# Another order for the last stage's work, and one exponential moved to GpSimd as a power

## The chip, the cores and the metric

The program runs on one core of one Trainium2 chip. The metric is device time in microseconds (us) of one execution; the kernel before takes 428.45 us (median of three runs, 428.07 to 429.23). Engines are named as in the profile: PE is TensorE's matmul side, DVE is VectorE, ACT is ScalarE, POOL is GpSimd.

## The reference

A small two-layer decoder on x of 4 x 256 x 128 and a context of the same shape. Six sublayers follow one another, each on a layer norm of x and added to x: a selective state space scan, a masked cross attention, a gated recurrent cell, causal attention with rotary positions, a correlation attention ("autocorrelation") and a mixture of experts. The change lies in the last two, for the second half of the batch:

```python
# correlation attention
corr = jnp.fft.irfft(jnp.fft.rfft(Q) * jnp.conj(jnp.fft.rfft(K)), n=Lv)
top_vals, top_idx = jax.lax.top_k(corr, k_top)            # k_top = 5
w = jax.nn.softmax(top_vals, axis=-1)
for i in range(k_top):                                    # t runs over the 8 channels of a head
    out = out + w[..., i, None] * take_along_axis(V, (t - top_idx[..., i]) % Dh)
# mixture of experts, E = 16, K = 4, hidden 64
g = sigmoid(xf @ gate_w.T)
topv, topi = jax.lax.top_k(g, K)
combine = zeros_like(g).at[arange(T)[:, None], topi].add(topv / sum(topv))
h = silu(xf @ e_win) * (xf @ e_vin) * combine.T[:, :, None]
out = silu(xf @ ws_in) * (xf @ vs_in) @ ws_out + h @ e_wout
```

## The kernel before

Every engine runs one in-order program, and semaphores connect them. PSUM's eight banks are two rings of four: one ring is read by ACT, the other by DVE. A matmul group may start only when the group four places earlier in its ring has been read.

The batch of four is worked in two pairs. For the correlation attention and the experts, `AORDER` (the causal attention's order) takes the first pair (p = 0) through the correlation attention, and `EORDER` (lines 406 to 412) takes the second pair (p = 1) through it while it places pair 0's expert products between its links. All engines walk the same list, `LORDER = AORDER + EORDER`, and each takes from a step its own part. So one list sets the order on PE, ACT, DVE and POOL at once.

The steps of `EORDER` and what each engine does in them:

- `rows5`, `turn5`, `queries`: the norm's rows on DVE (L1228), their transposes (PE L478), the query projection (PE L534), the copies out of PSUM on ACT (L968).
- `spectra`: PE takes the Fourier transform (L875), DVE multiplies it with the keys' spectrum in six instructions (L1547 to L1553).
- `delays`: PE transforms back (L884, L885), DVE finds the five largest values and their places (L1559, L1560), forms the differences to the largest (L1563, which raises `corr_diff`) and a one-hot table (L1566 to L1568).
- `weights`: ACT takes Exp of the differences (L1172, 128 partitions x 10), DVE turns them into a small block matrix (L1572 to L1578). ACT holds one table of functions at a time: the step brings an ACT_TABLE_LOAD for Exp, and the next Silu brings another.
- `mix` (PE L893, ACT L1179) and `out5` (PE L902, DVE L1236 and the statistics L1219 to L1222, POOL's root L1640 and L1641) write the layer's result to x.
- `rows6`, `turn6`, `logits` (PE L911, ACT L1183): the last norm and the gate's 16 logits.
- `choose`: 22 short dependent DVE instructions that pick four experts for every row (L1588 to L1606); `choice`: its result is transposed on PE (L929) and copied by DVE (L1610).
- `up` c: two matmul groups of 512 columns (PE L917, L919), Silu on ACT (L1190) and the product on DVE (L1615), for two experts, or for c = 8 the shared one. `weigh` c: PE spreads the experts' shares over the hidden rows (L923), DVE multiplies (L1621). `down`: the last product (L937) and the sum into x.

`up(0, c)`, `weigh(0, c)` and `choose(0, 0)` belong to pair 0, whose data are complete when `EORDER` begins. They are what PE can do while pair 1's chain is on another engine.

Of the kernel before, what the change touches and what calls it, by code (L numbers as in the profile page):

```python
# [5 lines left out]

# [1 line left out]

# [9 lines left out]
ALU = mybir.AluOpType  # L20
# [3 lines left out]
P = 128  # L24
# [18 lines left out]
TOPC = 5  # L43
# [49 lines left out]
def decoder(nc, io):  # L93
    ctx = ExitStack()
    with ctx:
        def sb(name, shape, dt=F32):
            return ctx.enter_context(nc.sbuf_tensor(name, shape, dt))[:]

        def sem(name):
            return ctx.enter_context(nc.semaphore(name))  # L100
# [5 lines left out]
        def pbank(uses, key, n=512):  # L106

            b = uses.first + uses.number[key] % 4
            return ps[:, b * 512:b * 512 + n]

        def two_banks(uses, first, second):

            assert uses.number[second] == uses.number[first] + 1
            b = uses.first + uses.number[first] % 4
            if uses.number[first] % 4 < 3:
                return [(ps[:, b * 512:(b + 2) * 512].rearrange("p (g n) -> p g n", g=2), slice(0, 2))]
            return [(pbank(uses, key).unsqueeze(1), slice(k, k + 1)) for k, key in enumerate((first, second))]
# [17 lines left out]
        rstd = sb("rstd", [P, 7, NT])  # L135
        rtmp = sb("rtmp", [P, 7, NT])
        half = sb("half", [P, 64])

# [114 lines left out]
        top, tope, delta, delf, roll = [a.f32(B * 8).rearrange("p (b n) -> p b n", b=B) for _ in range(5)]  # L255
# [85 lines left out]
        for n in range(B * XH + 9):  # L341
            b, h = n // XH, n % XH
# [38 lines left out]
        for n in range(4 * B + 5):  # L381
            u, b, i = n + LAG, n // 4, n % 4
# [20 lines left out]
            if 12 <= n < 19:  # L403
                AORDER.append((("turn5", "spectra", "weights", "out5", "rows6", "turn6", "logits")[n - 12], 0, 0))

        EORDER = [("rows5", 1, 0), ("up", 0, 8), ("turn5", 1, 0), ("up", 0, 0), ("queries", 1, 0), ("up", 0, 1), ("choose", 0, 0), ("spectra", 1, 0)]
        EORDER += [("up", 0, 2), ("delays", 1, 0), ("up", 0, 3), ("weights", 1, 0), ("up", 0, 4), ("choice", 0, 0), ("mix", 1, 0), ("up", 0, 5)]
        EORDER += [("out5", 1, 0), ("up", 0, 6), ("weigh", 0, 0), ("rows6", 1, 0), ("up", 0, 7)] + [("weigh", 0, c) for c in (1, 2, 3)]
        EORDER += [("turn6", 1, 0)] + [("weigh", 0, c) for c in (4, 5, 6, 7)] + [("logits", 1, 0), ("up", 1, 8), ("choose", 1, 0), ("down", 0, 0)]
        EORDER += [("up", 1, 0), ("down", 0, 1), ("up", 1, 1), ("choice", 1, 0), ("up", 1, 2)]  # L410
        EORDER += [step for c in range(3, 8) for step in (("weigh", 1, c - 3), ("up", 1, c))]
        EORDER += [("weigh", 1, c) for c in (5, 6, 7)] + [("down", 1, 2), ("down", 1, 3)]
        LORDER = AORDER + EORDER
# [9 lines left out]
        def sums_key(b, i):  # L423

            n = 4 * b + i + 2 * LAG
            return ("row", *rows_of(n, 0)[1]) if n < 4 * B else ("aback", b, i)

        def columns_of(n, gp):

            n -= LAG  # L430
            return [(n // 4, n % 4, g) for g in (2 - 2 * gp, 3 - 2 * gp)] if n >= 0 else []
# [11 lines left out]
        place_zero, prod_ready, mbd_ready, corr_diff, corr_exp = sem("place_zero"), sem("prod_ready"), sem("mbd_ready"), sem("corr_diff"), sem("corr_exp")  # L443
# [499 lines left out]
        def _(act):  # L943
# [9 lines left out]
            def full(key):  # L953

                act.wait_ge(act_full, for_act.number[key] + 1)

            def vec_bank_full(key):

                act.wait_ge(vec_full, for_vec.number[key] + 1)
# [5 lines left out]
            def copy_out(key, dst, src, scale=1.0):  # L965

                full(key)
                act.activation(dst, src, ACT.Copy, scale=scale).then_inc(act_free, 1)  # L968
# [166 lines left out]
            for kind, b, i in LORDER:  # L1135
                p, c, pair = b, i, (2 * b, 2 * b + 1)
                n = 4 * b + i
                if kind == "stack":
                    copy_out(("st2", b, i), qst[:, 1, 2 * i:2 * i + 2, b * S:(b + 1) * S],
                             pbank(for_act, ("st2", b, i)).rearrange("p (j q) -> p j q", j=2))  # L1140
                elif kind == "scores" and columns_of(b, i):
                    first, second = [("col", *key) for key in columns_of(b, i)]
                    full(second)
                    for scores, of in two_banks(for_act, first, second):
                        g = first[3] + of.start
                        act.activation(pT1[:, (b - LAG) % 3, g:g + of.stop - of.start, :], scores[:, :, 0:3 * P], ACT.Exp, scale=1.0 / 11.3125)\  # L1146
                           .then_inc(act_free, of.stop - of.start)
                elif kind == "pv":
                    if n >= 2:
                        vec_bank_full(sums_key((n - 2) // 4, (n - 2) % 4))  # L1150
                    copy_out(("apv", b, i), oc1[:, n % 2, :], pbank(for_act, ("apv", b, i), 256))
                elif kind == "turn":
                    if b >= 2:
                        vec_bank_full(("out4", b - 2))
                    copy_out(("oT1", b), oT1[:, b % 2, :], pbank(for_act, ("oT1", b), 256))
                elif kind == "lead":
                    lead(b, i)
                elif kind == "av":
                    attn_values(b)
                elif kind == "st":  # L1160
                    spread(b, i)
                elif kind == "corr_vo":
                    corr_vo(b)
                elif kind in ("turn4", "turn5", "turn6"):
                    for b in pair:
                        copy_uT(int(kind[-1]), b)
                elif kind == "queries":
                    for b in pair:
                        corr_rows("q", b)
                elif kind == "weights":  # L1170
                    act.wait_ge(corr_diff, p + 1)
                    act.activation(tope[:, 2 * p:2 * p + 2, 0:TOPC], delta[:, 2 * p:2 * p + 2, 0:TOPC], ACT.Exp).then_inc(corr_exp, 1)  # L1172
                elif kind == "mix":
                    full(("mix", p))
                    if p == 0:
                        act.wait_ge(place_zero, 1)
                    mix = pbank(for_act, ("mix", p), 256).rearrange("p (b t g) -> p b t g", b=2, t=2)
                    for hf in range(2):
                        last = act.activation(place[:, 2 * p:2 * p + 2, :, hf, hf::2], mix, ACT.Copy)  # L1179
                    last.then_inc(act_free, 1)  # L1180
                elif kind == "logits":
                    full(("gl", p))
                    act.activation(gex[:, 4 * p:4 * p + 4, :], pbank(for_act, ("gl", p), 4 * E).rearrange("p (t e) -> p t e", t=4), ACT.Exp,  # L1183
                                   scale=-1.0).then_inc(act_free, 1)
                elif kind == "up":
                    key = ("hin", p, c)
                    full(key)
                    if len(used) >= 2:
                        vec_bank_read(used[-2])
                    act.activation(sil[:, len(used) % 2, :], pbank(for_act, key), ACT.Silu).then_inc(act_free, 1)  # L1190
                    used.append(("vin", p, c))
# [436 lines left out]
        def _(pool):  # L1628
            steps = 0

            def after(ins):

                nonlocal steps
                steps += 1
                ins.then_inc(pool_step, 1)
                pool.wait_ge(pool_step, steps)
# [18 lines left out]
                pool.tensor_tensor(rnk[:, s, tile, :], ssq[:, s, tile, :], half[:, 0:XH], ALU.pow).then_inc(rnk_ready, 1)  # L1655

            after(pool.memset(half[:], -0.5))
            for b in range(B):
                norm_root(0, b)
            for b in range(B):  # L1660
# [26 lines left out]
            for kind, b, i in LORDER:  # L1687
                if kind == "lead":
                    pool.wait_ge(lead_ready, 3 + i)
                    pool.tensor_tensor(qh[:, i, 1, 512:1024], rot[:, i, 0, :], qh[:, i, 0, 512:1024], ALU.subtract).then_inc(rest_ready, 1)  # L1690
                elif kind == "out":
                    norm_root(5, b)
                    if b == 0:
                        after(pool.memset(place, 0.0))
                        pool.sem_inc(place_zero, 1)
                        after(pool.memset(gpad[:, :, E:PADE], -1.0))
                        after(pool.memset(gfind[:, :, TOPE:8], -1.0))
                        pool.sem_inc(gpad_set, 1)
                elif kind == "out5":
                    norm_root(6, 2 * b)  # L1700
                    norm_root(6, 2 * b + 1)
# [128 lines left out]
```

## Time and profile before

| what | value |
|---|---|
| median of three runs | 428.45 us (428.07 to 429.23) |
| profiled execution, its own time | 426.56 us |
| its span, first to last instruction | 424.8 us |
| PE busy | 364.2 us, 86% of the span |
| DVE busy | 252.1 us, 59% |
| ACT busy | 221.9 us, 52% |
| POOL busy | 93.7 us, 22% |
| mean granted TensorE clock | 0.956 |
| share of PE in the chain that ended last | 63% |
| share of DVE, ACT, POOL in that chain | 17%, 11%, 3% |

The span is what the trace covers; the execution's own time is 1.76 us more than it. The chain that ended last is followed back from the last instruction to whatever released each step, so its shares say where the time was decided, and busy shares say only how much an engine had to do. `EORDER` runs from about 350 us to the end of the span.

### The profile page before, as it was taken

How to read it: one execution, taken by the hardware profiler on the slowest of the kernel's cores; microseconds unless marked ns; L12 is line 12 of the kernel's file. 1: busy time of each engine (PE TensorE's matmuls, PEld its weight loads, DVE VectorE, ACT ScalarE, POOL GpSimd, SP SyncE). 2: the span in 40 equal slices, each digit the busy share in tenths (PEclk: the TensorE clock that was granted, in tenths of full speed). 3: DMA queues.
4: the chain of work that ended last, by engine and by line, in shares of the span. 5: the costliest groups of instructions: out<-in, count | busy, mean ns of one | idle time of the engine just before them, and what ended most of it. 6: DMA issues, size and time to landing. Idle time of an engine off the chain costs nothing.

```text
span 424.8 us, 8337 instructions
## 1 busy us (share of the span) xinstructions
PE 364.2 (86%) x3250; PEld 225.4 (53%) x3250; DVE 252.1 (59%) x659; ACT 221.9 (52%) x415; POOL 93.7 (22%) x147
## 2 busy tenths in 40 slices
PE   0887966989988999899989898898879789699997
PEld 0644533756655655656657645444546465346637
DVE  2788766296666626543534466847782555778352
ACT  1497553695765685576534643586663423243220
POOL 3300067403637453070102110200200020010000
PEclk9999888899999999999999998999996888899999
DMA  8300000000001200000004000000000000000000
GB/s 294 134 1 2 0 0 2 1 0 2 2 2 46 109 2 2 2 1 2 3 2 168 0 2 1 2 3 3 2 3 3 2 0 0 0 2 0 26 0 25
DMA packets 4789, 8.99 MB, mean 21 GB/s; under 512 B 400, under 2 KB 3600, under 8 KB 4368
## 3 DMA queue, kind: packets, MB, share of 16 engines
q1 hardware_dynamic: 4752, 8.48, 5.7%
q8 instruction: 26, 0.43, 0.4%
q14 instruction: 11, 0.09, 0.1%
HBM read 7.95 MB, written 0.52 MB: 20 GB/s over the span
## 4 chain that ended last, share of the span: by engine, by line
PE 63%; DVE 17%; ACT 11%; issue 3%; POOL 3%; DMA 2%; SPq 0%; DVEq 0%; ACTq 0%
PE ps L525 5%; PE ps L651 5%; PE ps L917 4%; PE ps L500 4%; PE ps L937 4%; PE ps L663 4%; PE ps L919 3%; ACT regA L1146 2%; DMA cx<-in_ctx 2%; PE ps L569 2%; PE ps L674 2%; DVE regA L1515 2%; PE ps L730 2%; ACT regB L1090 2%; PE ps L488 2%
## 5 line engine op out<-in xcount | busy, mean ns | idle before, releaser
L1090 ACT ACTIVATE regA<-ps,shift,rnk 128x256 f32<-128x256 f32 x80 | 38.2, 575 | 9.4 <-PE ps L651 9.4
L1655 POOL TENSOR_TENSOR rnk<-ssq,half 128x8 f32<-128x8 f32 x24 | 40.6, 1691 | 2.0
L1515 DVE TENSOR_REDUCE regA<-ps 128x6 f32<-128x768 f32 (+1 forms) x36 | 30.6, 863 | 14.4 <-PE ps L806 14.3
L1146 ACT ACTIVATE regA<-ps 128x768 f32<-128x768 f32 (+1 forms) x40 | 25.9, 681 | 19.2 <-PE ps L810 19.0
L1640 POOL TENSOR_SCALAR rtmp<-mv 128x2 f32<-128x2 f32 x24 | 6.1, 253 | 132.1 <-DVE mv L1222 131.9
L1190 ACT ACTIVATE regA<-ps 128x512 f32<-128x512 f32 x18 | 10.7, 597 | 37.8 <-PE ps L917 37.7
L968 ACT ACTIVATE regA<-ps 128x256 f32<-128x256 f32 (+2 forms) x44 | 20.9, 504 | 14.0 <-PE ps L835 10.4
L1090 ACT ACTIVATE regB<-ps,shift,rnk 128x256 f32<-128x256 f32 x48 | 23.3, 576 | 2.9 <-PE ps L651 2.8
L1615 DVE TENSOR_TENSOR regA<-regA,ps 128x512 f32<-128x512 f32 x18 | 12.4, 686 | 15.0 <-PE ps L919 13.2
L917 PE MATMUL ps<-uT,regB 128*128 128x512 f32 x36 | 21.0, 667 | 0.0
L478 PE MATMUL ps<-w_k,urow 128*128 128x128 f32 x40 | 8.4, 323 | 14.7 <-DVE urow L1228 14.5
L1228 DVE TENSOR_SCALAR urow<-x,mv,rstd 128x128 f32<-128x128 f32 x48 | 13.6, 340 | 10.7 <-POOL rstd L1680 6.2
L919 PE MATMUL ps<-uT,regB 128*128 128x512 f32 x36 | 19.4, 623 | 0.0
L1402 DVE RECIPROCAL regA<-ps 128x256 f32<-128x256 f32 x8 | 14.1, 1758 | 9.0 <-PE ps L663 9.0
L651 PE MATMUL ps<-regA,regB 64*128 64x256 f32 x128 | 19.1, 419 | 0.0
L651 PE MATMUL ps<-regA 64*128 64x256 f32 x128 | 17.2, 386 | 2.2 <-ACT regB L994 1.5
L1236 DVE TENSOR_TENSOR x<-x,ps 128x256 f32<-128x256 f32 x16 | 6.7, 416 | 20.5 <-PE ps L937 9.5
L500 PE MATMUL ps<-w_x,uT 128*128 128x512 f32 x32 | 17.2, 670 | 1.7 <-DVE uT L1394 1.7
L1641 POOL TENSOR_TENSOR rstd<-rtmp,half 128x2 f32<-128x2 f32 x24 | 17.3, 721 | 2.0
L968 ACT ACTIVATE regB<-ps 128x512 f32<-128x512 f32 (+1 forms) x25 | 11.8, 499 | 10.8 <-PE ps L551 4.8
L937 PEld LDWEIGHTS ps<-regB,regA 128*128 128x128 f32 x144 | 16.5, 192 | 1.5 <-issue 1.0
L1289 DVE TENSOR_TENSOR regA<-ps,regA 128x256 f32<-128x256 f32 x16 | 6.8, 422 | 17.1 <-PE ps L525 13.4
(296 smaller groups left out, 909.4 us busy)
## 6 DMA issues: line engine op xcount, KB each, us to landing
regB<-in_e SPq DMA_DIRECT2D x1, 1736.0 KB, 6.7
w_x<-in_xw SPq DMA_DIRECT2D x1, 1219.0 KB, 10.8
w_k<-in_k SPq DMA_DIRECT2D x1, 1157.0 KB, 6.2
regA<-in_h SPq DMA_DIRECT2D x1, 544.0 KB, 6.1
w_m<-in_m SPq DMA_DIRECT2D x1, 530.0 KB, 7.0
w_f<-in_f SPq DMA_DIRECT2D x1, 514.5 KB, 9.0
x<-in_x SPq DMA_DIRECT2D x1, 512.0 KB, 3.9
cx<-in_ctx SPq DMA_DIRECT2D x1, 512.0 KB, 8.3
```

Of the source, the lines that this page charges most:

```text
L500: pe.matmul(t, (uT[0] if s else cnT)[:, tile // 2, tile % 2 * P:(tile % 2 + 1) * P], w, start=True, stop=True)\
L525: last = pe.matmul(t[32 * g:32 * g + 32, :], of[:, at:at + 32], pT[4 * c + g][:, kt, :], start=(kt == 0), stop=(kt == 3))
L651: last = pe.matmul(banks[r][:, kt % 2 * 256:(kt % 2 + 1) * 256], keys[rows, :], qT[rows, c, at:at + S], start=True, stop=True)
L917: pe.matmul(t, w1, uT[0][:, 2 * p:2 * p + 2, :], start=True, stop=True).then_inc(act_full, 1)
L919: pe.matmul(t, w3, uT[0][:, 2 * p:2 * p + 2, :], start=True, stop=True).then_inc(vec_full, 1)
L937: last = pe.matmul(t[:, hf * P:(hf + 1) * P], hid[:, k, at:at + P], G["w_out"][:, k * P:(k + 1) * P], start=(k == 8), stop=(k == 7))
L968: act.activation(dst, src, ACT.Copy, scale=scale).then_inc(act_free, 1)
L1090: last = act.activation(pT[n % XH][:, 2 * v + kt, :], scores[:, kt, :], ACT.Exp, bias=shift[:, 1:2], scale=rnk[:, v, 2 * b + kt, n % XH:n ...
L1146: act.activation(pT1[:, (b - LAG) % 3, g:g + of.stop - of.start, :], scores[:, :, 0:3 * P], ACT.Exp, scale=1.0 / 11.3125)\
L1515: last = vec.tensor_reduce(mx[:, b % 2, i, heads, :], scores[:, :, 0:3 * P].rearrange("p g (m k) -> p g m k", m=3), AX.X, ALU.max)
L1641: pool.tensor_tensor(dst, tmp, half[:, 0:n], ALU.pow).then_inc(done, 1)
L1655: pool.tensor_tensor(rnk[:, s, tile, :], ssq[:, s, tile, :], half[:, 0:XH], ALU.pow).then_inc(rnk_ready, 1)
```

## The change

Three things are edited. `EORDER` is another list of the same steps. `choose(0, 0)` and `choice(0, 0)` come earlier, the `weigh` steps of pair 0 are spread out instead of standing together near the end, and `weights`, `mix` follow each other with nothing between. On line 1170 of the kernel before, ACT's part of the step `weights` is left out for pair 1. POOL takes it instead: it raises e to the differences, element by element, with a tile `euler` filled with 2.71828 at the program's start. The semaphore `corr_exp`, on which DVE waits, is then raised by POOL.

```diff
+        euler = sb("euler", [P, 2 * TOPC])
...
-        EORDER = [("rows5", 1, 0), ("up", 0, 8), ("turn5", 1, 0), ("up", 0, 0), ("queries", 1, 0), ("up", 0, 1), ("choose", 0, 0), ("spectra", 1, 0)]
...
+        EORDER = [("rows5", 1, 0), ("choose", 0, 0), ("up", 0, 8), ("turn5", 1, 0), ("up", 0, 0), ("queries", 1, 0), ("up", 0, 1), ("spectra", 1, 0)]
...
-                elif kind == "weights":
-                    act.wait_ge(corr_diff, p + 1)
+                elif kind == "weights" and p == 0:
+                    act.wait_ge(corr_diff, 1)
                     act.activation(tope[:, 2 * p:2 * p + 2, 0:TOPC], delta[:, 2 * p:2 * p + 2, 0:TOPC], ACT.Exp).then_inc(corr_exp, 1)
...
             after(pool.memset(half[:], -0.5))
+            after(pool.memset(euler, math.e))
...
+                elif kind == "weights" and b == 1:
+                    pool.wait_ge(corr_diff, 2)
+                    pool.tensor_tensor(tope[:, 2:4, 0:TOPC], euler.rearrange("p (b n) -> p b n", b=2), delta[:, 2:4, 0:TOPC], ALU.pow).then_inc(corr_exp, 1)
```

What the list does is seen in the engines' programs. Lines of the changed kernel are numbered two higher than before in what follows (L917 becomes L919, L919 becomes L921, and so on).

PE, from `up(0, 2)` on, before: L917 and L919 are an `up`, L884 and L885 are `delays`, L929 is `choice(0)`, L893 is `mix(1)`.

```order
L917 MATMUL ps<-uT,regB 128x512
L919 MATMUL ps<-uT,regB 128x512
L884 MATMUL ps<-w_k,w_m 128x256
L885 MATMUL ps<-w_k,w_m 128x256
L884 MATMUL ps<-w_k,w_m 128x256
L885 MATMUL ps<-w_k,w_m 128x256
L917 MATMUL ps<-uT,regB 128x512
L919 MATMUL ps<-uT,regB 128x512
L917 MATMUL ps<-uT,regB 128x512
L919 MATMUL ps<-uT,regB 128x512
L929 MATMUL ps<-regA 48x128 x4
L893 MATMUL ps<-w_k,w_f 128x128 x2
```

The same stretch of PE now, from `choice(0)` (L931) over `delays` (L886, L887), `up(0, 3)`, `weigh(0, 0)` (L925), `up(0, 4)`, `up(0, 5)` and `weigh(0, 1)` to `mix(1)` (L895):

```order
L931 MATMUL ps<-regA 48x128 x4
L886 MATMUL ps<-w_k,w_m 128x256
L887 MATMUL ps<-w_k,w_m 128x256
...
L919 MATMUL ps<-uT,regB 128x512
L921 MATMUL ps<-uT,regB 128x512
L925 MATMUL ps<-regA 128x512
L919 MATMUL ps<-uT,regB 128x512
L921 MATMUL ps<-uT,regB 128x512
L919 MATMUL ps<-uT,regB 128x512
L921 MATMUL ps<-uT,regB 128x512
L925 MATMUL ps<-regA 128x512
L895 MATMUL ps<-w_k,w_f 128x128 x2
```

`choice(0)` has moved from behind `delays` to ahead of it. Between `delays` and `mix(1)` stood two ups and the choice; now three ups and two `weigh` stand there.

DVE, before, from the one-hot table (L1568) over the product of `up(0, 3)` (L1615) through the five parts of `weights(1)`:

```order
L1568 TENSOR_TENSOR w_x<-w_f,w_k 128x80
L1615 TENSOR_TENSOR regA<-regA,ps 128x512
L1572 TENSOR_REDUCE w_x<-w_f 128x2
L1573 RECIPROCAL w_x<-w_x 128x2
L1574 TENSOR_TENSOR w_x<-w_x,w_f 128x80
L1575 TENSOR_REDUCE w_f<-w_x 128x16
L1576 TENSOR_TENSOR w_f<-w_f,w_x 128x16
L1578 TENSOR_TENSOR w_f<-w_f,w_k 128x128 x2
```

The same now; L1617 is an up's product, L1623 a `weigh`'s:

```order
L1570 TENSOR_TENSOR w_x<-w_f,w_k 128x80
L1617 TENSOR_TENSOR regA<-regA,ps 128x512
L1623 TENSOR_TENSOR regA<-regA,ps 128x512
L1617 TENSOR_TENSOR regA<-regA,ps 128x512 x2
L1623 TENSOR_TENSOR regA<-regA,ps 128x512
L1574 TENSOR_REDUCE w_x<-w_f 128x2
L1575 RECIPROCAL w_x<-w_x 128x2
L1576 TENSOR_TENSOR w_x<-w_x,w_f 128x80
L1577 TENSOR_REDUCE w_f<-w_x 128x16
L1578 TENSOR_TENSOR w_f<-w_f,w_x 128x16
L1580 TENSOR_TENSOR w_f<-w_f,w_k 128x128 x2
```

Where one product stood ahead of `weights(1)` on DVE, five do.

PE at the last norm, before: behind `up(0, 7)` come `weigh(0, 1..3)`, `turn6` (L478), four more `weigh`, the logits (L911) and the shared expert's up.

```order
L923 MATMUL ps<-regA 128x512 x3
L478 MATMUL ps<-w_k,urow 128x128 x4
L923 MATMUL ps<-regA 128x512 x4
L911 MATMUL ps<-regB,uT 128x16 x4
L917 MATMUL ps<-uT,regB 128x512
L919 MATMUL ps<-uT,regB 128x512
L937 MATMUL ps<-regB,regA 128x128 x18
```

The same now:

```order
L925 MATMUL ps<-regA 128x512 x4
L480 MATMUL ps<-w_k,urow 128x128 x4
L925 MATMUL ps<-regA 128x512
L913 MATMUL ps<-regB,uT 128x16 x4
L939 MATMUL ps<-regB,regA 128x128 x36
```

Three of the four `weigh` behind `turn6` have gone ahead of it or further up, and both `down` of pair 0 follow the logits directly. On DVE `rows6` stood ahead of `weigh(0, 1)`; it now stands behind `weigh(0, 3)` to `weigh(0, 5)`.

## Rows read from the trace of the kernel before

**Rows 1.** The page, 40 slices: granted TensorE clock in tenths.

```profile
PEclk9999888899999999999999998999996888899999
```

**Rows 2.** Chain of waits, 350 to 374 us: start, us, engine and line.

```profile
359.12 0.20 DVE regA L1588
...
362.96 0.20 DVE regA L1606
...
370.68 1.28 ACT L1172
```

**Rows 3.** Timeline of PE: start, us, line, shapes, count, idle before it and its releaser.

```profile
358.32 1.89 PE L875 MATMUL ps<-cx,w_k 128*128 128x256 f32 x8
360.04 1.02 PE L917 MATMUL ps<-uT,regB 128*128 128x512 f32 x2
...
365.80 0.67 PE L884 MATMUL ps<-w_k,w_m 128*128 128x256 f32 x2 [3.88 <-DVE w_m L1553]
...
371.01 1.02 PE L917 MATMUL ps<-uT,regB 128*128 128x512 f32 x2
...
373.85 0.71 PE L893 MATMUL ps<-w_k,w_f 128*128 128x128 f32 x4 [0.62 <-DVE w_f L1578]
...
387.87 4.18 PE L937 MATMUL ps<-regB,regA 128*128 128x128 f32 x36
391.89 1.02 PE L917 MATMUL ps<-uT,regB 128*128 128x512 f32 x2
...
399.44 0.40 PE L929 MATMUL ps<-regA 128*48 128x128 bf16 x4
...
401.69 0.39 PE L923 MATMUL ps<-regA 48*128 48x512 bf16 x1
```

**Rows 4.** Timeline of DVE, the same columns.

```profile
352.88 0.60 DVE L1228 TENSOR_SCALAR urow<-x,mv,rstd 128x128 f32<-128x128 f32 x2 [0.65 <-POOL rstd L1641]
...
363.07 0.42 DVE L1547 TENSOR_TENSOR cnT<-ps,regB 128x256 f32<-128x256 f32 x1
...
368.36 0.43 DVE L1559 MAX8 w_f<-ps 128x8 f32<-128x256 f32 x1 [2.11 <-PE ps L885]
...
370.23 0.17 DVE L1563 TENSOR_TENSOR w_f<-w_f 128x10 f32<-128x10 f32 x1
...
370.73 0.24 DVE L1568 TENSOR_TENSOR w_x<-w_f,w_k 128x80 f32<-128x80 f32 x1
...
372.22 0.17 DVE L1572 TENSOR_REDUCE w_x<-w_f 128x2 f32<-128x10 f32 x1 [0.26 <-ACT w_f L1172]
...
382.84 4.26 DVE L1621 TENSOR_TENSOR regA<-regA,ps 128x512 f32<-128x512 f32 x7
```

**Rows 5.** Groups of POOL's instructions by form: busy us, mean ns.

```profile
L1655 POOL TENSOR_TENSOR rnk<-ssq,half 128x8 f32<-128x8 f32 x24 | 40.6, 1691 | 2.0
L1641 POOL TENSOR_TENSOR rstd<-rtmp,half 128x2 f32<-128x2 f32 x24 | 17.3, 721 | 2.0
```

**Rows 6.** Stretches: length, busy us (instructions) of PE, PEld, DVE, ACT, POOL; clock, DMA.

```profile
315.70:319.20 3.50, 1.59 (x26) 0.86 (x20) 3.36 (x11) 2.20 (x5) 0.94 (x2) 1.00 0.00 0
319.40:326.00 6.60, 6.60 (x49) 4.43 (x46) 0.53 (x3) 3.37 (x6) 0.00 (x0) 0.50 0.02 5
329.10:332.90 3.80, 2.71 (x28) 1.84 (x28) 1.93 (x8) 0.85 (x2) 0.00 (x0) 1.00 0.00 0
333.00:336.30 3.30, 1.41 (x30) 0.63 (x22) 2.99 (x15) 1.85 (x4) 0.00 (x0) 1.00 0.00 0
336.40:343.10 6.70, 6.57 (x42) 5.38 (x46) 2.04 (x10) 1.75 (x4) 0.81 (x2) 0.50 0.01 2
346.60:350.00 3.40, 2.49 (x19) 1.92 (x18) 0.92 (x5) 1.82 (x5) 0.25 (x1) 1.00 0.00 0
350.00:353.40 3.40, 3.40 (x7) 1.51 (x6) 2.17 (x9) 1.44 (x2) 0.93 (x2) 0.50 0.00 0
...
367.10:370.40 3.30, 3.30 (x7) 1.76 (x6) 1.94 (x8) 0.33 (x1) 0.00 (x0) 0.50 0.00 0
```

More of the change, by code:

```diff
@@ L9 @@
+import math
 from contextlib import ExitStack
@@ L404, in decoder @@
                 AORDER.append((("turn5", "spectra", "weights", "out5", "rows6", "turn6", "logits")[n - 12], 0, 0))
-        EORDER = [("rows5", 1, 0), ("up", 0, 8), ("turn5", 1, 0), ("up", 0, 0), ("queries", 1, 0), ("up", 0, 1), ("choose", 0, 0), ("spectra", 1, 0)]
[L407 to L410, printed above, removed]
+        EORDER = [("rows5", 1, 0), ("choose", 0, 0), ("up", 0, 8), ("turn5", 1, 0), ("up", 0, 0), ("queries", 1, 0), ("up", 0, 1), ("spectra", 1, 0)]
+        EORDER += [("up", 0, 2), ("choice", 0, 0), ("delays", 1, 0), ("up", 0, 3), ("weigh", 0, 0), ("up", 0, 4), ("up", 0, 5), ("weigh", 0, 1)]
+        EORDER += [("weights", 1, 0), ("mix", 1, 0), ("up", 0, 6), ("weigh", 0, 2), ("out5", 1, 0), ("up", 0, 7)] + [("weigh", 0, c) for c in (3, 4, 5)]
+        EORDER += [("rows6", 1, 0), ("weigh", 0, 6), ("turn6", 1, 0), ("weigh", 0, 7), ("logits", 1, 0), ("choose", 1, 0)]
+        EORDER += [("down", 0, 0), ("down", 0, 1), ("up", 1, 8), ("choice", 1, 0), ("up", 1, 0), ("up", 1, 1), ("up", 1, 2)]
         EORDER += [step for c in range(3, 8) for step in (("weigh", 1, c - 3), ("up", 1, c))]
```

## The prediction, made before the changed kernel ran

> **What bounds the kernel now.** I read the page's line of the clock first: full in most slices, 6 and 8 tenths where the causal attention ends and the last stage begins [rows 1]. Then the chain of waits from 350 us on, the timelines of PE and DVE over the same stretch, and last the stretches that show the clock beside PE's busy time. PE is busy from 350 us to the end but for a few places, so in this stage time is PE's own work, its waits, and the time it runs at half clock. The waits: 3.88 us ahead of `delays`, where DVE is in `choose` and the spectrum product follows it [rows 2 to 4]; 0.62 us ahead of `mix` [rows 3]; and 0.45 us in two small ones among the `weigh` steps that I read in the same timeline. Together 4.95 us. The clock fell once after 360 us, from 367.1 to 370.4 [rows 6]: `delays` and `up(0, 3)` took 371.01 - 365.80 = 5.21 us [rows 3], where at full clock they cost 1.72 each (the transform of equal size ran from 358.32 to 360.04, an up is four of the 512-column instructions and the two before `down` and after show 0.86 a pair). One such fall costs 5.21 - 3.44 = 1.77 us of PE time.
>
> **The change, walked along PE at full clock.** Everything up to 360.04 us stands on PE as before. I keep the trace's times as the start and end with `up(1, 2)`, whose last instruction is followed by `weigh` at 401.69 [rows 3]; behind it the two programs are the same.
>
> `choose(0)` moves to 353.5 on DVE, where the rows of the norm end [rows 4]. It lasts 363.16 - 359.12 = 4.04 us [rows 2] and ends at 357.5. Queued behind it on DVE are the products of `up(0, 8)` and `up(0, 0)`, 0.61 us each (4.26 for seven [rows 4]), and ACT's Silu of `up(0, 1)` waits for the first. They are done by 358.7 and the third by 359.4, ahead of the transform's end at 360.2, and each ring slot they hold is asked for later than that. So this part costs PE nothing; the cover is up to 1 us wide.
>
> The spectrum product then starts with the transform's end, 358.32 + 1.89 = 360.21, instead of 363.07 [rows 3, 4]. From its start to `delays` on PE took 365.80 - 363.07 = 2.73 us, so `delays` starts at 363.0. PE has `up(0, 2)` to 361.8 and `choice(0)` to 362.2. **Wait 1: 0.8 us** instead of 3.88.
>
> `delays` ends at 364.7, `up(0, 3)` at 366.4, `weigh(0, 0)`, `up(0, 4)`, `up(0, 5)`, `weigh(0, 1)` at 370.7. A bf16 step between two ups costs 401.69 - 399.44 - 1.72 = 0.53 us [rows 3]. On DVE the search starts at 364.9; the differences are there 370.40 - 368.36 = 2.04 us later, at 366.95, and the one-hot table 370.97 - 368.36 = 2.61 us later, at 367.5 [rows 4]. Then five products stand ahead of `weights`. Two run at once, to 368.7; the product of `up(0, 5)` cannot start before that up's end at 370.4, and it and `weigh(0, 1)` take 1.2 us, to 371.7. Only then come the parts of `weights`: from L1572 to `mix` on PE took 373.85 - 372.22 = 1.63 us [rows 3, 4]. `mix` starts at 373.3, while PE ran dry at 370.7. **Wait 2: 2.6 us** instead of 0.62. The order takes away the cover that it had filled in.
>
> The removed Exp and its table load (1.28 us at 370.68 in the chain [rows 2]) and the reload for Silu behind it do not pay here: the power on POOL has from 366.95 to 371.7. No row shows a power with e as base. The nearest are powers of 8 and 2 elements a partition at 1.691 and 0.721 us [rows 5]; they grow by 0.16 us an element, so 10 cost 2.0 us. That is the value I take. If a base of e and an unconstrained exponent cost twice that, 4.0, it still ends ahead of 371.7; if it costs next to nothing, nothing is won. Behind it in POOL's queue wait only the roots of `out5`, eight microseconds later. The memset of `euler` at the start stands ahead of a root that waits for x anyway: nothing, or 0.1 us.
>
> `mix` to 373.9, `up(0, 6)` and `weigh(0, 2)` to 376.1, `out5` 1.8 to 377.9, `up(0, 7)` to 379.6, four `weigh` at 0.3 to 380.85. On DVE the product of `up(0, 7)` and three `weigh` run from 379.7 to 382.1; `rows6` stands behind them, and its first half takes 0.55 (0.60 for two [rows 4]). POOL's root is ready at 380.3. `turn6` starts at 382.75. **Wait 3: 1.9 us**, and 0.6 us more between the two halves of `turn6` and ahead of the logits, which wait for ACT's copy. Before, `rows6` was early and three `weigh` covered it. The logits end at 385.0; both `down` take 391.89 - 387.87 = 4.02 us each [rows 3], which covers `choose(1)` (4.04 us plus the exponential, done by 390); then `up(1, 8)`, `choice(1)` with its 0.53, and three ups: 400.5.
>
> So at full clock the walk ends 1.2 us ahead of 401.7. In waits that is 0.8 + 2.6 + 1.9 + 0.6 = 5.9 against 4.95, 1.0 us more, less the one fall of 1.77 us that the walk leaves out; the rest, 0.4, is bf16 steps that now end in a wait, where their 0.2 us tail costs nothing.
>
> **The clock is the larger term.** In this trace the clock stood at 0.50 from 319.4 after a stretch with PE busy 1.59 of 3.50 us, and from 336.4 after 1.41 of 3.30 [rows 6], where PE waited in one piece for 1.8 and 2.1 us. It also fell at 350.0 after 346.6 to 350.0, PE busy 2.49 of 3.40 [rows 6], a stretch of transposes, 16-column logits and three small waits. It did not fall after 329.1 to 332.9, with a wait of 1.1 us. Wait 2 is longer than those before two falls. Wait 3 is as long, and `turn6`, `weigh` and the logits behind it are the mixture of 346.6 to 350.0. So two falls are likelier than one, each followed by work that PE must do at 0.50: `up(0, 6)` to `out5`, and the first `down`. At 1.77 each, 3.5 us; I take off 0.4 because half-clock time may reach into a wait. -1.2 + 3.5 - 0.4 = **+1.9 us**. The profiled execution would go from 426.56 to 428.5; it lies 1.9 us below the median of the runs, and I carry the difference to that median: 428.45 + 1.9 = 430.35, **430.3 us**.
>
> A page of the Trainium skill speaks against this: "TensorE: Matmul & The Clock Gate", section "HAM oscillation — how this bites in real kernels", has as its rule that single long idle gaps must be avoided to keep the clock high. By that rule the change, whose longest gap is 2.6 us in place of 3.88, would lose the fall and get none. The trace disagrees: falls after waits of 1.8 and 2.1 us stand in it.
>
> **The rivals.**
> - *The clock holds* (that rule as a mechanism here): waits of 2.6 and 1.9 us cause no fall. 428.45 - 1.2 = 427.3. For it: a wait of 1.1 us left the clock alone. Against: the three falls above. 0.13.
> - *One fall*: 428.45 - 1.2 + 1.77 = 429.0. For it: the fall at 319.4 needed one wait, and the same waits need not fall alike in every execution. 0.23.
> - *DVE drains faster than I walk it*, so waits 2 and 3 shrink by 1 us together and the clock holds: 426.3, faster. Against: the durations are this trace's own. 0.10.
> - *The power is the bound*, slower: `weights` on DVE waits for POOL instead of following the product of `weigh(0, 1)`. It decides from 371.7 - 366.95 = 4.7 us on. At 8 us, four times my value, wait 2 grows by 3.3: 430.3 + 3.3 = 433.6. 0.05.
> - The change does what it says with certainty for the table loads: they are gone from the program. That they bounded anything is what the walk denies.
>
> **The numbers.** My forecast of two falls (or three, 1.4 us more) has 0.49. A measurement of this kernel can tell about 0.3%, 1.3 us, from no change. Slower: 0.49 + 0.05, and a small part of *one fall*, 0.02: 0.56. The same: 0.21 of *one fall* and 0.09 of *the clock holds*: 0.30. Faster: 0.10 and 0.04: 0.14. The range: from *the clock holds*, 427.3, to three falls, 430.3 + 1.4 = 431.7, widened a little for the power: 427.2 to 432.0. The likeliest case alone has 429.4 to 431.8.
>
> **What would show it.** PE's wait ahead of `delays` is 0.8 us, the clock over it 1.00. Ahead of `mix` PE waits 2.6 us, released by DVE's L1580, and POOL's power ended before DVE's L1574 began. Ahead of `turn6` 1.9 us, released by DVE's rows. The stretches behind these two waits show 0.50 for 3.4 us each. ACT has two table loads fewer. I am wrong if the waits are there and the clock stays at 1.00, or if DVE reaches `weights` before 371 us.

## The result: 2.0 us slower, and the profile after

The changed kernel takes 428.85 us (median of 20 executions, 426.70 to 430.29), the kernel before 426.83 us (median of 20, 423.93 to 429.23). The ratio is 1.0054 with a 95% interval of 1.003 to 1.0077: slower by 0.3 to 0.8%. The profiled execution took 427.84 us with a span of 426.1, against 426.56 and 424.8 before. The ratios, here and below, are estimated from all the executions of both kernels, so they are not exactly the quotients of the medians.

PE's timeline of the changed kernel, from `up(0, 2)` (L919, L921) over the three waits to the first `weigh` behind `up(1, 2)`; the last bracket is the idle time before a row and who ended it:

```profile
357.90 1.02 PE L919 MATMUL ps<-uT,regB 128*128 128x512 f32 x2
...
360.83 0.67 PE L886 MATMUL ps<-w_k,w_m 128*128 128x256 f32 x2 [0.72 <-DVE w_m L1555]
...
371.32 0.81 PE L895 MATMUL ps<-w_k,w_f 128*128 128x128 f32 x4 [2.54 <-DVE w_f L1580]
371.92 1.92 PE L919 MATMUL ps<-uT,regB 128*128 128x512 f32 x2
...
382.56 1.20 PE L480 MATMUL ps<-w_k,urow 128*128 128x128 f32 x4 [1.85 <-DVE urow L1230]
383.69 0.60 PE L925 MATMUL ps<-regA 48*128 48x512 bf16 x1
384.23 1.89 PE L913 MATMUL ps<-regB,uT 128*128 128x16 f32 x8
...
402.96 0.39 PE L925 MATMUL ps<-regA 48*128 48x512 bf16 x1
```

Before, the same stretch ran from 360.04 to 401.69 [rows 3], 41.65 us. It now runs from 357.90 to 402.96, 45.06 us: 3.4 us more. Ahead of `delays` the wait fell from 3.88 [rows 3] to 0.72 us; ahead of `mix` it grew from 0.62 [rows 3] to 2.54; ahead of `turn6` 1.85 us are new. The clock over that stretch (length; busy us and instructions of PE, PEld, DVE, ACT, POOL; granted clock; DMA):

```profile
361.00:368.80 7.80, 7.78 (x22) 3.62 (x21) 5.34 (x16) 1.79 (x3) 1.96 (x1) 1.00 0.00 0
368.80:371.30 2.50, 0.00 (x0) 0.00 (x0) 2.33 (x9) 0.00 (x0) 0.00 (x0) 1.00 0.00 0
371.80:375.20 3.40, 3.40 (x7) 1.14 (x5) 0.00 (x0) 1.27 (x3) 0.00 (x0) 0.50 0.02 5
375.30:380.70 5.40, 5.28 (x26) 2.85 (x25) 4.68 (x14) 0.60 (x1) 1.86 (x4) 1.00 0.00 2
380.70:382.00 1.30, 0.01 (x1) 0.00 (x0) 1.30 (x4) 0.00 (x0) 0.00 (x0) 1.00 0.00 0
382.10:385.40 3.30, 2.84 (x11) 1.85 (x11) 2.19 (x6) 1.97 (x3) 0.00 (x0) 0.50 0.00 0
385.50:388.80 3.30, 3.30 (x16) 3.30 (x17) 2.22 (x18) 1.51 (x2) 0.00 (x0) 0.50 0.00 0
```

Two falls (stretches at half the clock) stand in it. The first lies behind the wait for `mix`, where the up pair that takes 0.86 us at full clock takes 1.7 (L919 from 371.92). The second covers 382.0 to 388.9: `turn6`, the logits, and the start of `down`. That is some 10.2 us at half clock where 3.4 stood before [rows 6].

Who let PE wait for `mix` is read from DVE's and POOL's timelines of the changed kernel:

```profile
368.50 0.69 DVE L1617 TENSOR_TENSOR regA<-regA,ps 128x512 f32<-128x512 f32 x1 [1.03 <-PE ps L921]
369.11 0.68 DVE L1623 TENSOR_TENSOR regA<-regA,ps 128x512 f32<-128x512 f32 x1
369.71 0.15 DVE L1574 TENSOR_REDUCE w_x<-w_f 128x2 f32<-128x10 f32 x1
```

```profile
364.96 1.96 POOL L1704 TENSOR_TENSOR w_f<-euler,w_f 128x10 f32<-128x10 f32 x1 [14.31 <-DVE w_f L1565]
```

The power ends at 366.92. DVE begins `weights` only at 369.71, without a gap behind the two products of `up(0, 5)` and `weigh(0, 1)`, and the first of those waited 1.03 us for PE. So PE waits for DVE, which waited for PE: the steps that should cover the chain (`up(0, 5)` and `weigh(0, 1)`) stand ahead of it on DVE too.

One caution on this pair of profiles. The spans differ by 1.3 us although the stretch differs by 3.4. The rest lies ahead of it, in steps that are the same on PE in both: `up(0, 2)` started 2.14 us earlier in the changed kernel's execution. From 315 to 345 us the mean clock was 0.77 before and 0.89 after.

```profile
315.00:345.00 30.00, 24.88 (x268) 16.84 (x254) 14.89 (x58) 11.04 (x22) 2.80 (x6) 0.77 0.01 2
```

```profile
315.00:345.00 30.00, 24.17 (x282) 16.27 (x281) 17.31 (x67) 11.60 (x24) 3.74 (x8) 0.89 0.01 2
```

The first row is the kernel before, the second the changed one. Falls differ between executions of one program: in 32 executions of the kernel before on one chip, the three fastest (424.2 to 424.3 us) had a mean granted clock of 0.964 and the three slowest (428.4 to 428.9 us) one of 0.948. The 20 executions of each kernel here spread over 5.3 us (before) and 3.6 us (changed). 0.948 is the lowest value that either kernel shows; 13 of the 20 executions of the changed kernel had it, and 10 of 60 of the kernel before.

### The profile page after: what moved, and what is told of

It reads as the page before. It is cut to its first block, busy times and chain, and to the rows that moved or that the text cites. A ratio compares the mean times of both kernels' runs of the same rounds, so it can differ in the third digit from the quotient of the medians.

```text
span 426.1 us, 8336 instructions
## 1 busy us (share of the span) xinstructions
PE 365.7 (86%) x3250; PEld 226.5 (53%) x3250; DVE 252.7 (59%) x659; ACT 219.1 (51%) x412; POOL 95.6 (22%) x149
## 4 chain that ended last, share of the span: by engine, by line
PE 67%; DVE 14%; ACT 10%; issue 3%; POOL 3%; DMA 2%; SPq 0%; DVEq 0%; ACTq 0%
PE ps L527 5%; PE ps L653 5%; PE ps L939 4%; PE ps L919 4%; PE ps L502 4%; PE ps L921 4%; PE ps L665 4%; PE ps L571 3%; PE ps L490 2%; ACT regA L1148 2%; DMA cx<-in_ctx 2%; PE ps L676 2%; DVE regA L1517 2%; PE ps L732 2%; ACT regB L1092 2%
## 5 line engine op out<-in xcount | busy, mean ns | idle before, releaser
L480 PE MATMUL ps<-w_k,urow 128*128 128x128 f32 x40 | 9.3, 352 | 16.5 <-DVE urow L1230 16.3
L1617 DVE TENSOR_TENSOR regA<-regA,ps 128x512 f32<-128x512 f32 x18 | 12.3, 686 | 15.1 <-PE ps L921 14.9
L919 PE MATMUL ps<-uT,regB 128*128 128x512 f32 x36 | 20.9, 665 | 0.0
L921 PE MATMUL ps<-uT,regB 128*128 128x512 f32 x36 | 19.9, 638 | 0.0
L653 PE MATMUL ps<-regA,regB 64*128 64x256 f32 x128 | 18.1, 402 | 0.0
L939 PE MATMUL ps<-regB,regA 128*128 128x128 f32 x144 | 18.0, 290 | 0.0
L939 PEld LDWEIGHTS ps<-regB,regA 128*128 128x128 f32 x144 | 17.7, 205 | 0.5 <-DVE regA L1617 0.5
```

The lines of the kernel that those rows point to most:

```text
L653: last = pe.matmul(banks[r][:, kt % 2 * 256:(kt % 2 + 1) * 256], keys[rows, :], qT[rows, c, at:at + S], start=True, stop=True)
L919: pe.matmul(t, w1, uT[0][:, 2 * p:2 * p + 2, :], start=True, stop=True).then_inc(act_full, 1)
L921: pe.matmul(t, w3, uT[0][:, 2 * p:2 * p + 2, :], start=True, stop=True).then_inc(vec_full, 1)
L939: last = pe.matmul(t[:, hf * P:(hf + 1) * P], hid[:, k, at:at + P], G["w_out"][:, k * P:(k + 1) * P], start=(k == 8), stop=(k == 7))
```

## The experiments

Theory A: two new waits cost about what the removed one gave, and the clock's falls behind them are the larger term. Rivals: B, only the waits cost; C, the power on GpSimd costs. The table has the median, the median of the kernel before as it ran beside it on the same chip, the ratio of the two with its interval, the stretch from the start of `up(0, 2)` to the first `weigh` of pair 1, and the half-clock time in it, from one profile. The runs were made on several chips, so medians are compared through the kernel before beside them.

| kernel | median us | before beside it, us | ratio to before | stretch us | half clock in it, us |
|---|---|---|---|---|---|
| before | 426.83 | 426.83 | 1 | 41.65 | 3.4 |
| changed | 428.85 | 426.83 | 1.0054 (1.003 to 1.0077) | 45.06 | 10.2 |
| e1, changed, waits filled | 424.77 | 425.43 | 0.9981 (0.9961 to 1.0002) | 40.98 | 0 |
| e2, before, power alone | 425.72 | 425.43 | 1.0011 (0.9978 to 1.0044) | 41.84 | 3.4 |
| e3, before, order alone | 428.17 | 425.43 | 1.0068 (1.0046 to 1.009) | 45.12 | 10.2 |
| e4, changed, `weights` earlier | 424.15 | 425.43 | 0.9970 (0.9945 to 0.9996) | 41.07 | 6.8 |
| e5, changed, `rows6` earlier | 423.71 | 425.54 | 0.9978 (0.9946 to 1.0011) | 40.88 | 3.4 |
| e6, e4 and e5 together | 421.88 | 425.54 | 0.9898 (0.9852 to 0.9944) | 38.52 | 3.4 |
| e7, before, `choose` early | 420.97 | 425.54 | 0.9888 (0.984 to 0.9935) | 40.97 | 6.8 |
| e8, e6 with idle products | 418.38 | 425.54 | 0.9816 (0.9772 to 0.986) | 36.89 | 0 |
| e9, more of them | 417.72 | 426.33 | 0.9827 (0.9771 to 0.9883) | 37.44 | 0 |
| e10, e7 with idle products | 418.76 | 426.33 | 0.9830 (0.9781 to 0.9879) | 38.13 | 0 |
| e11, before with idle products | 420.48 | 426.33 | 0.9898 (0.9838 to 0.9957) | 40.97 | 0 |

**e1, waits filled.** PE gets idle work where it would wait: the PSUM bank of the next step is taken first, products that nobody reads are written to it, and the step's own first product overwrites it.

```diff
+            def filler(t, n):
+                for _ in range(n):
+                    pe.matmul(t, KB["ident"], KB["expand"][:, 0:512], start=True, stop=True)
...
                 t = act_bank(("uT", k, b))
+                if (k, b) == (6, 2):
+                    filler(t, 8)
+                pe.wait_ge(ln6_rows if k == 6 else ln_rows, norm_count(k, b))
...
                     t = act_bank(("mix", p))
+                    if p == 1:
+                        filler(t, 10)
+                    pe.wait_ge(mbd_ready, p + 1)
```

> The changed kernel with idle work in two waits: 10 bf16 products of 512 columns (0.21 us each) ahead of mix and 8 ahead of turn6, into the PSUM bank that the next step overwrites. Theory A (the two waits let the clock fall, and the falls are the larger term): the wait ahead of mix shrinks to about 0.4 us, nothing else starts earlier, but the clock holds 1.00 behind it and mostly behind turn6; 2 to 3.5 us less than the changed kernel, 0 to 1.5 us less than the kernel before. Rival B (only the waits themselves cost): the same time as the changed kernel within 0.5 us, about 2 us more than before.

Measured: 0.7% under the changed kernel by the two ratios, 4.08 us in the stretch. In the profile (PE's timeline; L478 is the idle product) `mix` waits for the same DVE instruction as before, and starts as late as it did:

```profile
371.64 2.33 PE L478 MATMUL ps<-regA 128*128 128x512 bf16 x10
374.24 0.71 PE L904 MATMUL ps<-w_k,w_f 128*128 128x128 f32 x4 [0.27 <-DVE w_f L1589]
...
381.87 1.90 PE L478 MATMUL ps<-regA 128*128 128x512 bf16 x8
383.78 0.44 PE L487 MATMUL ps<-w_k,urow 128*128 128x128 f32 x2
```

```profile
374.30:381.80 7.50, 7.38 (x33) 3.92 (x33) 4.55 (x14) 1.87 (x4) 1.86 (x4) 1.00 0.02 3
381.80:385.20 3.40, 3.14 (x14) 1.19 (x13) 3.08 (x9) 0.75 (x2) 0.00 (x0) 1.00 0.00 0
385.20:401.80 16.60, 16.53 (x100) 12.05 (x101) 7.46 (x31) 5.20 (x8) 0.00 (x0) 1.00 0.06 17
```

`mix` starts 374.24 - 360.82 = 13.42 us behind `up(0, 2)`, exactly as in the changed kernel (371.32 - 357.90), and PE does no real work in the two waits. The clock holds 1.00 throughout. What follows goes faster: from `mix` to `turn6` 9.54 us instead of 11.24, from `turn6` to the `weigh` that ends the stretch 18.02 instead of 20.40. So the 4.08 us are the clock's: 1.70 for the first fall and 2.38 for the second. Rival B falls.

**e2 and e3, the change taken apart.** e2 is the kernel before with the edits on ACT and POOL and its own `EORDER`; e3 is the kernel before with the new `EORDER` and Exp on ACT.

> The kernel before with the power on GpSimd and its own order. Theory A (the order is the cause): within 0.5 us of the kernel before; the power takes 1.96 us where Exp with the wait for its table took 1.8, so DVE's weights start 0.2 to 0.3 us later, and no wait for mix comes of it beyond that. Rival C (the power, or GpSimd beside DVE, is the cause): 1.5 to 2 us more than the kernel before.

> The kernel before with the new order and Exp still on ACT. Theory A: as the changed kernel, about 2 us more than before; the table load has the 1.0 us in which ACT is idle behind Silu of up(0,5) and then 1.3 us more, DVE's weights start at the same time within 0.2 us. Rival C (the power costs): within 0.5 us of the kernel before. Rival D (the power is a gain that the order hides): 0.5 us or more over the changed kernel.

Measured: the power alone makes no difference that can be told (1.0011, with an interval up to 1.0044), the order alone gives the whole loss (1.0068) and the same stretch, 45.12 against 45.06 us. PE's row at `mix`, first e2, then e3:

```profile
372.51 0.71 PE L895 MATMUL ps<-w_k,w_f 128*128 128x128 f32 x4 [0.80 <-DVE w_f L1580]
```

```profile
371.97 0.91 PE L893 MATMUL ps<-w_k,w_f 128*128 128x128 f32 x4 [2.64 <-DVE w_f L1578]
```

The power makes 0.62 us of wait [rows 3] into 0.80 in the old order, and 2.64 into 2.54 in the new. Rival C falls, since the loss is there in full without the power. Rival D (a gain of 0.5 us or more by the power, hidden by the order) has no support in the stretch, where e3 and the changed kernel differ by 0.06 us; the times can't exclude it, as the two ratios differ by 0.14%, less than either interval. The two removed table loads, 2.6 us of ACT, moved PE's wait by 0.2 us or less in either direction.

**e4 and e5, each new wait undone.** e4 moves `weights` ahead of `up(0, 5)`; e5 moves `rows6` ahead of three `weigh`.

```diff
-        EORDER += [..., ("up", 0, 4), ("up", 0, 5), ("weigh", 0, 1)]
-        EORDER += [("weights", 1, 0), ("mix", 1, 0), ...
+        EORDER += [..., ("up", 0, 4), ("weights", 1, 0), ("up", 0, 5), ("weigh", 0, 1)]
+        EORDER += [("mix", 1, 0), ...
```

```diff
-        ... ("up", 0, 7)] + [("weigh", 0, c) for c in (3, 4, 5)]
-        EORDER += [("rows6", 1, 0), ("weigh", 0, 6), ("turn6", 1, 0), ...
+        ... ("up", 0, 7), ("rows6", 1, 0)] + [("weigh", 0, c) for c in (3, 4, 5)]
+        EORDER += [("weigh", 0, 6), ("turn6", 1, 0), ...
```

> The changed kernel with the step weights(1) ahead of up(0,5) and weigh(0,1) instead of behind them, so that these two cover DVE's chain before mix. Theory A: the wait ahead of mix falls from 2.54 to about 0.4 us, the fall of the clock behind it goes too; 3 to 4 us less than the changed kernel, 1 to 2 us less than the kernel before. Rival B (waits alone cost): 2.1 us less than the changed kernel. Rival E (DVE is the bound there): the wait moves to out5 or up(0,6), less than 1 us gained.

> The changed kernel with rows6 right behind up(0,7), ahead of the weigh steps 3 to 5, so that weigh(0,3..6) on PE and on DVE no longer stand between the norm and turn6. Theory A: the wait ahead of turn6 (1.85 us) falls to about 0.5 us, since GpSimd's root ends only then; the stretch from up(0,2) to up(1,2) gets 1.3 us shorter by the wait and up to 3.4 us by the clock; 2 to 4 us less than the changed kernel. Rival B (waits alone cost): 1.3 us less.

Measured: e4 shortens the stretch by 3.99 us. Its PE timeline has the wait for `mix` at 0.22 us, the up behind it at full clock, and the wait for `turn6` unchanged:

```profile
368.81 0.71 PE L895 MATMUL ps<-w_k,w_f 128*128 128x128 f32 x4 [0.22 <-DVE w_f L1580]
369.36 1.02 PE L919 MATMUL ps<-uT,regB 128*128 128x512 f32 x2
...
378.35 1.20 PE L480 MATMUL ps<-w_k,urow 128*128 128x128 f32 x4 [1.84 <-DVE urow L1230]
```

2.3 us of this are the wait, 1.7 the fall. e5 shortens the stretch by 4.18 us: the wait for `turn6` is gone from PE's timeline, the fall behind it too, and the wait of 2.54 us at `mix` stays with its fall:

```profile
371.00 0.86 PE L895 MATMUL ps<-w_k,w_f 128*128 128x128 f32 x4 [2.54 <-DVE w_f L1580]
...
380.44 0.95 PE L480 MATMUL ps<-w_k,urow 128*128 128x128 f32 x4
```

Both came out as theory A had it. In e4 no wait has appeared at `up(0, 6)` or `out5`, so rival E falls too. The fall behind the wait for `mix` stands in all three profiles with a wait of 2.5 us or more there (changed, e3, e5), and the one behind the wait for `turn6` in all three with 1.8 us or more there (changed, e3, e4). By the ratios e4 and e5 are each 0.8% under the changed kernel.

**e6, both moves.**

> Both moves in one kernel: weights(1) ahead of up(0,5), and rows6 ahead of weigh(0,3..5). Theory A: no wait above 0.8 us is left behind 357 us and the clock stays at 1.00 from there to the end; the stretch from up(0,2) to up(1,2), 45.06 us in the changed kernel and 41.65 before, takes 37 to 38 us; 4 to 5.5 us less than the kernel before. Rival B (waits alone cost, the clock follows anyway): 1.5 to 2 us less than before.

Measured: ratio 0.9898, stretch 38.52 us against the 37 to 38 expected. One part of the expectation missed: the clock did not stay at 1.00.

```profile
358.40:379.40 21.00, 19.56 (x75) 9.72 (x73) 17.24 (x50) 5.76 (x11) 3.82 (x5) 1.00 0.00 1
379.50:382.90 3.40, 3.40 (x18) 3.40 (x18) 3.26 (x20) 1.96 (x3) 0.00 (x0) 0.50 0.00 0
383.00:396.90 13.90, 13.90 (x80) 9.45 (x78) 4.71 (x13) 2.39 (x4) 0.00 (x0) 1.00 0.07 20
```

No wait above 0.8 us is left in the stretch, and a fall still stands behind `turn6` and the logits. It resembles the fall at 350.0 in the kernel before [rows 6], which also came behind transposes and logits with small waits. But e5 has the same order from `rows6` on and passed this place at full clock, so these steps stand with a fall in one profile and without one in another.

**e7, the early choice alone,** in the kernel before:

```diff
-        EORDER = [("rows5", 1, 0), ("up", 0, 8), ..., ("up", 0, 1), ("choose", 0, 0), ("spectra", 1, 0)]
+        EORDER = [("rows5", 1, 0), ("choose", 0, 0), ("up", 0, 8), ..., ("up", 0, 1), ("spectra", 1, 0)]
-        EORDER += [("up", 0, 2), ("delays", 1, 0), ..., ("up", 0, 4), ("choice", 0, 0), ("mix", 1, 0), ...
+        EORDER += [("up", 0, 2), ("choice", 0, 0), ("delays", 1, 0), ..., ("up", 0, 4), ("mix", 1, 0), ...
```

> The kernel before, Exp on ACT, with choose(0) and choice(0) moved early as in the changed kernel and nothing else. Theory A (this part of the change is a gain, the rest loses it): the wait of 3.88 us ahead of delays falls to 0.7, the one ahead of mix grows from 0.6 to 1.5 us at most, the clock mostly holds; 3 to 4.5 us less than before. Rival F (the early choose delays the products of up(0,8) and up(0,0) and so PE's banks): within 1 us of before.

Measured: 0.9888, 4.6 us by the medians. The wait ahead of `delays` is 0.72 us, the one ahead of `mix` 1.47 us with no fall behind it:

```profile
368.97 0.71 PE L893 MATMUL ps<-w_k,w_f 128*128 128x128 f32 x4 [1.47 <-DVE w_f L1578]
```

Rival F falls. So the change held a gain of about 1% (0.7 to 1.6%), and the rest of its order spent it and 0.5% more. In this profile 6.8 us at half clock stand from 380.3 on, where the logits begin, so the stretch of one execution shows little of the gain (40.97 us); the six executions show it. The kernel before ran the same steps at full clock in its profile. First e7, then the kernel before:

```profile
380.40:387.00 6.60, 6.60 (x19) 4.53 (x20) 2.98 (x7) 2.10 (x3) 0.00 (x0) 0.50 0.00 0
```

```profile
382.70:387.50 4.80, 4.35 (x21) 2.40 (x21) 4.40 (x8) 3.16 (x5) 0.00 (x0) 1.00 0.00 0
```

**e8 to e11, idle products also in the first pair's waits.** In e8 `filler` stands ahead of the first pair's waits of `turn5`, `turn6`, `delays` and `mix`, and ahead of the second pair's `delays`; the lines below show them in this order. e9 has some more there and adds it ahead of the logits and of the last `out`. e10 is e7's order and e11 the kernel before, both with e9's products and with some fitted to their own waits: 6 ahead of the second `mix` in e10; 16 instead of 3 ahead of the second `delays`, and 2 ahead of the second `mix`, in e11.

```diff
+                filler(t, {(5, 0): 6, (6, 0): 2}.get((k, b), 0))
...
+                    filler(t, 4 if p == 0 else 3)
...
+                    filler(t, 8 if p == 0 else 0)
```

> Both moves as in the kernel before this one, and idle bf16 products of 512 columns in waits of the first pair's chain too (6 ahead of turn5, 4 ahead of delays, 8 ahead of mix, 2 ahead of turn6) and 3 ahead of the second delays. Theory A (the clock falls where PE waits, anywhere): the falls near 319, 336 and 350 us go, 10 to 17 us of half clock; 3 to 7 us less than without the idle products. Rival G (idle products get in the way of the real ones, or the clock is not held by them): no gain.

> As the run with idle products and both moves, with 3 more idle products ahead of both logits steps and of the last output product, and 8, 9 and 3 instead of 6, 8 and 2 elsewhere. Theory A: the fall that was left at 345.8 us goes as well, and those behind turn6 of the second pair stay away; 0.5 to 2 us less than that run (418.4), at 416.5 to 418. Rival G (too many products get in the way): 0 to 1 us more than it.

> The kernel before with choose(0) and choice(0) early, Exp on ACT, and the idle products of the run before this one, 6 ahead of the second mix where 1.47 us were waited. Theory A: within 1 us of it, 416.5 to 418.5, since the order behind wait 1 matters little once the clock is held. Rival H (the power and both moves matter by themselves): 2 us more or worse.

> The kernel before in its own order, with the same idle products and 16 in the wait of 3.88 us ahead of delays. Theory A: every fall from 315 us on goes, some 14 to 20 us of half clock, while the waits stay; 3 to 6 us less than the kernel before, 3 to 4 us more than the two runs before this one, which have no long wait. Rival B (the clock is not what costs): within 1 us of the kernel before.

Measured: 0.9816, 0.9827, 0.9830 and 0.9898. e11 against the kernel before is the price of the clock in an order that nobody changed: 1.0% (0.4 to 1.6%), or 5.9 us by the medians, with its wait of 3.88 us still there, filled by idle products. Its clock from 315 us on, where the kernel before had 0.50 for 20.5 us:

```profile
315.00:345.00 30.00, 28.55 (x320) 18.24 (x324) 17.31 (x69) 13.05 (x28) 3.74 (x8) 1.00 0.01 2
345.00:350.00 5.00, 3.98 (x13) 1.76 (x13) 2.84 (x10) 2.44 (x5) 0.94 (x2) 1.00 0.00 0
350.00:415.00 65.00, 63.38 (x302) 37.91 (x303) 39.43 (x123) 17.39 (x29) 1.86 (x4) 1.00 0.02 7
```

Most of this lies ahead of the stretch, in the first pair's chain, which the change doesn't touch. `up(0, 2)` starts at 354.56 in e11 against 360.04 before [rows 3], 5.5 us earlier, and the stretch itself is only 0.7 us shorter:

```profile
354.56 1.02 PE L927 MATMUL ps<-uT,regB 128*128 128x512 f32 x2
...
395.53 0.39 PE L933 MATMUL ps<-regA 48*128 48x512 bf16 x1
```

e9's additional products took the last fall away and brought nothing that can be told from e8: its median is 0.7 us lower, its ratio 0.1% higher, and its stretch 0.55 us longer, since products now stand where PE had hardly waited. With the clock held, the power and the rest of the new order with its two moves (e9) bring nothing over e7's two steps (e10) that six executions can tell: the intervals of e9 and e10 overlap almost wholly, against rival H's 2 us or more, though a difference of 1 us would not be seen. Rival G holds only in so far as e9's additional products cost what they brought. e11 lies 1.7 and 2.8 us above e10 and e9 by the medians, and 0.7%, about 3 us, by the ratios, so at or below the low edge of the 3 to 4 us expected. e8 is the version to keep: 418.38 us, 1.8% under the kernel before beside it (1.4 to 2.3%), and faster than both kernels. e9 and e10 can't be told from it.

## Why the prediction was right, and where it was off

The forecast was slower by 1.9 us; the medians of 20 differ by 2.0. The mechanism was the one forecast, but one term of its sum was a quarter too small, and that the totals agree so closely is luck. Step by step:

- *`choose` early costs nothing and leaves 0.8 us ahead of `delays`*: 0.72 us. e7 shows the part by itself as a gain of 1.1%.
- *Wait 2, 2.6 us, made by the products ahead of `weights`*: 2.54 us, released by DVE's L1580, and POOL's power ended 2.8 us before DVE's L1574 began. e4 undoes it. One of the signs of being wrong did appear as it was worded: DVE reached `weights` at 369.71, before 371. But this execution was 2.14 us ahead at `up(0, 2)` (357.90 against 360.04), so in the walk's own time that is 371.85, against 371.7.
- *The power costs 2.0 us and is covered*: 1.96 us, and e2 and e3 agree that it moves nothing.
- *Wait 3, 1.9 us*: 1.85 us. e5 undoes it. The 0.6 us of smaller waits behind it were 0.17 + 0.15 us in e1.
- *The walk at full clock*, 40.5 us for the stretch (400.5 - 360.04): e1, which keeps every wait and holds the clock, took 40.98. The walk was 0.5 us short, in small pieces.
- *Two falls at 1.77 us, 3.1 in all*: two falls came, but the second lasted 6.8 us instead of 3.4. Half-clock time cost 4.08 us (45.06 - 40.98). This term was mis-sized by 1.0 us. By e1 the first fall cost 1.70 us, close to the 1.77 taken; the second cost 2.38. In its 6.8 us PE ran `turn6`, a `weigh`, the logits and the start of `down`. Why it lasted twice as long is not tested.
- *The carry to the median*: I put the profiled execution 1.9 us below the median, from three runs. Twenty runs have the median at 426.83, 0.3 us above it. That is why the forecast of 430.3 lies 1.5 us above the measured 428.85, while the difference is right. The profiled execution of the changed kernel took 427.84, not 428.5, with a stretch 3.4 us longer and a luckier clock ahead of it.

In the stretch the forecast was +1.9 us and the two profiles show +3.4: the walk's 0.5 and the falls' 1.0 are short in the same direction. The medians moved by 2.0 us only (2.3 by the ratio). The difference is most likely the falls that come in one execution of a kernel and not in another, for which the forecast had no term; how they divide over the 20 executions is open. So the closeness of 1.9 to 2.0 is better than the steps behind it. What the runs show is the mechanism: order alone gives the loss (e3), either move takes it back (e4, e5), and filled waits take it back without moving any work (e1).

The page of the Trainium skill weighed there, "TensorE: Matmul & The Clock Gate", section "HAM oscillation — how this bites in real kernels", asks for single long idle gaps to be avoided. Here the clock fell behind gaps of 2.54 and 1.85 us, which by that rule are harmless, and in e6 with no gap above 0.8 us. The measurement decides. What the rule aims at, a PE that is kept at work, does pay here: e11 gains 1.0% by it.

## What to carry to other kernels

A step placed to cover another engine's chain covers it only if that engine takes it behind the chain; where one list orders all engines, each cover step brings its own work there, so put the chain's link first and the cover behind it (e4, e5). Price a wait with the clock behind it: here the waits of 2.54 and 1.85 us cost 4.08 us more through the clock. Where no cover is left, idle products into the PSUM bank that is about to be overwritten hold the clock at no cost to the real work, if they end before the wait does.

## What the runs showed of the hardware

- The clock fell behind a wait of 2.54 us (changed kernel), not behind one of 1.47 us (e7), and fell with no wait above 0.8 us where PE ran transposes and 16-column logits (e6). It did not fall on the same steps in e5. The fall behind the wait for `mix` lasted 3.4 us, the one behind the wait for `turn6` 6.8 us (changed kernel).
- Idle bf16 products of 512 columns in PE's waits kept the clock up: 0 us at half clock from 315 us to the end of the span in e9, e10 and e11, against 20.5 us in the kernel before.
- Falls differ between executions of one program (mean granted clock 0.948 to 0.964 in the kernel before, 4 to 5 us of time). Two kernels' profiles should be compared over the stretch that was changed, and their times over many executions.
- GpSimd's power with e as base took 1.96 us for 128 x 10, close to the 2.0 on the line through the root's 0.72 for 2 and 1.69 for 8 elements a partition [rows 5].
